# Reading token rows back, and loading attention weights, one stage earlier

### Which function is being tuned?

```python
def reference(...):
    h = _L0_tok_ref(x, ...)          # 3 Haar levels, each band weighted, 3 Haar levels back
    h = jnp.concatenate([h, _L0_txt_ref(x_txt, ...)], axis=1)      # (16, 256 + 32, 256)
    h = h + _L0_attn_ref(_layernorm(h, axis=-1), Wq, bq, Wk, bk, Wv, bv, Wo, bo)
    h = h + _L0_ffn_ref(_layernorm(h, axis=-1), ...)               # latent attention, 8 experts
    h = h + _L1_attn_ref(_layernorm(h, axis=-1), L1_attn_U)
    h = h + _L1_ffn_ref(_layernorm(h, axis=-1), ...)               # 16 experts
    return h

def _L0_attn_ref(x, Wq, bq, Wk, bk, Wv, bv, Wo, bo):   # 16 heads of 64, Wq, Wk, Wv: 256 x 1024
    pattern = jnp.einsum('bhid,bhjd->bhij', k, q) * scale
    prob = jax.nn.softmax(pattern, axis=-2)
    out = jnp.einsum('bhis,bhid->bhsd', prob, v)
    return concat @ Wo + bo
```

### Which lines change?

The tile `h` is there from the start. In `stage_front`, SyncE reads each quarter of `h` back from `h0` once its four groups of stores have landed (and, for the first, once all text rows are stored), behind the issue of the next group's stores. The last quarter is read back behind its own stores, and nothing in `stage_front` waits for it to land. The buffer `raw` holds four blocks, and the first four (Wq and Wk) are loaded in `stage_front`, behind its own weights. The two blocks of Wv are loaded in `stage_attention`, behind the biases and `wo`, the second one when the first has landed. The output of the dot products that nobody reads goes into `out_rows`, and the text rows are computed in place, which makes the two tiles `scratch` and `text_out` unnecessary.

```diff
--- before.py
+++ after.py
@@ -146,7 +146,7 @@
     coarse = sb("coarse", [128, NI, 32], F32)
     back = [sb(f"back{lv}", [128, 512 >> 2 * lv], F32) for lv in range(2)]
     vv = sb("vv", [128, 512], F32)
-    scratch = sb("scratch", [128, 3 * 512], F32)
+    scratch = out_rows[:, 0].rearrange("p r o -> p (r o)")

     w_band = [sb(f"w_band{lv}", [128, 3, (512 >> 2 * lv) * 3], F32) for lv in range(3)]
     w_app = sb("w_app", [128, 32], F32)
@@ -163,7 +163,6 @@
     lora = sb("lora", [128, 4, 8], F32)
     lora_t = sb("lora_t", [8, 4, 128], F32)
     lora_b = sb("lora_b", [8, D], F32)
-    text_out = sb("text_out", [128, 4, D], F32)
     p_sum = pb("p_sum", [128, BANK], F32)
     p_lora_t = pb("p_lora_t", [128, BANK], F32)
     p_lora = pb("p_lora", [128, 4, BANK], F32)
@@ -193,13 +192,25 @@
                     sp.dma_start(w_band[lv][32 * m:32 * m + 32], src).then_inc(weights_in, 16)
             for m in range(4):
                 sp.dma_start(w_app[32 * m:32 * m + 32], A["L0_tok_Wa"].rearrange("(p q) k -> p (q k)", p=32)).then_inc(weights_in, 16)
+            for i, (name, k) in enumerate(ATTENTION_WEIGHTS[:AHEAD]):
+                sp.dma_start(keep["raw"][:, i], rows_of(A["L0_attn_" + name])[:, k]).then_inc(keep["raw_in"], 16)
+
+            def load_back(t):
+                sp.wait_ge(rows_out[t % 2], 16 * 4 * (t // 2 + 1))
+                n = NT // NI
+                sp.dma_start(keep["h"][:, t * n:t * n + n], h0.rearrange("(n p) d -> p n d", p=TR)[:, t * n:t * n + n])\
+                  .then_inc(keep["h_in"][t], 16)
+
             for t in range(NI):
                 sp.wait_ge(rows_done, t + 1)
                 for m in range(4):
                     sp.dma_start(h0_img[4 * t + m, 0:IMG].rearrange("(p r) d -> p r d", r=8),
                                  out_rows[32 * m:32 * m + 32, t % 2]).then_inc(rows_out[t % 2], 16)
-            for u in range(2):
-                sp.wait_ge(rows_out[u], 16 * 4 * (NI // 2))
+                if t == 1:
+                    sp.wait_ge(text_stored, 16 * 16)
+                if t:
+                    load_back(t - 1)
+            load_back(NI - 1)

         @block.scalar
         def _(act):
@@ -213,7 +224,7 @@
             act.wait_ge(text_done, 4)
             for q in range(4):
                 for m in range(4):
-                    act.dma_start(h0_img[4 * q + m, IMG:S], text_out[32 * m:32 * m + 32, q]).then_inc(text_stored, 16)
+                    act.dma_start(h0_img[4 * q + m, IMG:S], text[32 * m:32 * m + 32, q]).then_inc(text_stored, 16)
             act.wait_ge(text_stored, 16 * 16)

         @block.gpsimd
@@ -354,8 +365,12 @@
                     dve.wait_ge(lora_full, 1)
                     dve.wait_ge(text_in, 64)
                     for q in range(4):
-                        dve.scalar_tensor_tensor(out=text_out[:, q], in0=p_lora[:, q, 0:D], scalar=2.0, in1=text[:, q],
+                        dve.scalar_tensor_tensor(out=text[:, q], in0=p_lora[:, q, 0:D], scalar=2.0, in1=text[:, q],
                                                  op0=ALU.mult, op1=ALU.add).then_inc(text_done, 1)
+
+
+ATTENTION_WEIGHTS = [(name, k) for name in ("Wq", "Wk", "Wv") for k in range(KD)]
+AHEAD = 4


 class Heads:
@@ -793,7 +808,7 @@
     k_t = sb("k_t", [128, 2, 2, 2, S], F32R)
     v = sb("v", [TR, 2, 2, NJ, 4, 2, HD], F32R)
     o_t = sb("o_t", [128, 4, S], F32)
-    raw = sb("raw", [128, 2, E], F32)
+    raw, raw_in, h_in = keep["raw"], keep["raw_in"], keep["h_in"]
     banks = [pb(f"ring{i}", [128, BANK], F32) for i in range(5)]


@@ -850,13 +865,12 @@
     turned_x = Tally(sem("turned_x"), KD, KD)
     xn_done = Tally(sem("xn_done"), NJ, NJ)
     norm = Norm(sem, sb, "ln1", ahead=1)
-    h_in = [sem(f"h_in{i}") for i in range(4)]
     zero = sb("zero_rows", [128, 1, D], F32)
     zero_done, xs_zeroed = sem("zero_done"), sem("xs_zeroed")
     w_in, raw_high, raw_low = (sem("attn_" + n) for n in ("w_in", "raw_high", "raw_low"))
-    raw_in = [sem(f"attn_raw_in{u}") for u in range(2)]
     v_zeroed, consts, bq_done = sem("v_zeroed"), sem("attn_consts"), sem("bq_done")
-    raws = [(name, w, k, scale) for name, w, scale in (("Wq", wq, HD ** -0.5), ("Wk", wk, 1.0), ("Wv", wv, 1.0)) for k in range(KD)]
+    scaled = {"Wq": (wq, HD ** -0.5), "Wk": (wk, 1.0), "Wv": (wv, 1.0)}
+    raws = [(*scaled[name], k) for name, k in ATTENTION_WEIGHTS]

     def full_v(g, i):

@@ -871,21 +885,16 @@

         @block.sync
         def _(sp):
-            h0 = keep["h0"].rearrange("(n p) d -> p n d", p=TR)
-            n = NT // 4
-            sp.dma_start(h[:, 0:n], h0[:, 0:n]).then_inc(h_in[0], 16)
-            blocks = [rows_of(A["L0_attn_" + name])[:, k] for name, w, k, scale in raws]
-            for i in range(2):
-                sp.dma_start(raw[:, i], blocks[i]).then_inc(raw_in[i], 16)
             for t, name in ((bq, "bq"), (bk, "bk"), (bv, "bv")):
                 sp.dma_start(t[:, :], column(A["L0_attn_" + name], 128), allow_slow_non_contiguous=True).then_inc(w_in, 16)
             sp.dma_start(wo[:, :, :], rows_of(A["L0_attn_Wo"])).then_inc(w_in, 16)
             sp.dma_start(bo[:, :], A["L0_attn_bo"].partition_broadcast(1)).then_inc(w_in, 16)
-            for i in range(2, len(raws)):
-                sp.wait_ge(raw_low, i - 1)
-                sp.dma_start(raw[:, i % 2], blocks[i]).then_inc(raw_in[i % 2], 16)
-            for i in range(1, 4):
-                sp.dma_start(h[:, i * n:(i + 1) * n], h0[:, i * n:(i + 1) * n]).then_inc(h_in[i], 16)
+            for i in range(AHEAD, len(raws)):
+                sp.wait_ge(raw_low, i - AHEAD + 1)
+                if i > AHEAD:
+                    sp.wait_ge(raw_in, 16 * i)
+                name, k = ATTENTION_WEIGHTS[i]
+                sp.dma_start(raw[:, i % AHEAD], rows_of(A["L0_attn_" + name])[:, k]).then_inc(raw_in, 16)
             sp.wait_ge(zero_done, 1)
             xs = keep["xs"].rearrange("(n p) d -> p n d", p=128)
             some = 5
@@ -930,9 +939,9 @@

         @block.scalar
         def _(act):
-            for i, (name, w, k, scale) in enumerate(raws):
-                act.wait_ge(raw_in[i % 2], 16 * (i // 2 + 1))
-                act.activation(w[:, 0, k], raw[:, i % 2], ACT.Copy, scale=scale).then_inc(raw_high, 1)
+            for i, (w, scale, k) in enumerate(raws):
+                act.wait_ge(raw_in, 16 * max(i + 1, AHEAD))
+                act.activation(w[:, 0, k], raw[:, i % AHEAD], ACT.Copy, scale=scale).then_inc(raw_high, 1)
             act.wait_ge(w_in, 16 * 5)
             act.activation(bq[:, :], bq[:, :], ACT.Copy, scale=HD ** -0.5).then_inc(bq_done, 1)
             act.wait_ge(bq_done, 1)
@@ -1116,9 +1125,9 @@
                 return parts

             prepare(lambda j: h[:, j:j + 1], at_first)
-            for i, (name, w, k, scale) in enumerate(raws):
+            for i, (w, scale, k) in enumerate(raws):
                 dve.wait_ge(raw_high, i + 1)
-                dve.scalar_tensor_tensor(out=w[:, 1, k], in0=raw[:, i % 2], scalar=scale, in1=w[:, 0, k].bitcast(F32),
+                dve.scalar_tensor_tensor(out=w[:, 1, k], in0=raw[:, i % AHEAD], scalar=scale, in1=w[:, 0, k].bitcast(F32),
                                          op0=ALU.mult, op1=ALU.subtract).then_inc(raw_low, 1)
             dve.wait_ge(zero_done, 1)
             for parity in range(2):
@@ -2988,9 +2997,12 @@
             "ys": nc.dram_tensor("ys", [32 * 384, D], F32).ap(),
             "out": out,
         }
+        keep["h"] = big("h")
+        keep["raw_in"] = sem("attn_raw_in")
+        keep["h_in"] = [sem(f"h_in{i}") for i in range(4)]
+        early = ExitStack()
+        keep["raw"] = early.enter_context(nc.sbuf_tensor("raw", [128, AHEAD, 1024], F32))
         for stage in STAGES:
-            if stage is stage_attention:
-                keep["h"] = big("h")
             if stage is stage_latent:
                 keep["rows"] = big("rows")
             if stage is stage_distance:
@@ -3005,6 +3017,9 @@
                 sb = lambda name, shape, dt: here.enter_context(nc.sbuf_tensor(name, shape, dt))
                 pb = lambda name, shape, dt: here.enter_context(nc.psum_tensor(name, shape, dt))
                 stage(nc, A, keep, stage_sem, sb, pb)
+
+            if stage is stage_attention:
+                early.close()

             nc.clear_and_free_semaphores(stage_sems)
             nc.all_engine_barrier()
```

### What does the profiler show before the change?

One profiled execution on the slowest core, in us unless ns is written; L12 is line 12 of the kernel. 1 busy time (PEld: TensorE's weight loads), 2 busy tenths in 40 slices (PEclk: granted clock), 3 DMA queues, 4 the chain that ended last, 5 costly groups with the idle time before them and its releaser, 6 DMA issues. The chain is left out here.

```text
span 4200.7 us, 85856 instructions
## 1 busy us (share of the span) xinstructions
PE 3592.7 (86%) x26342; PEld 3190.5 (76%) x26342; DVE 2746.4 (65%) x6611; ACT 2261.7 (54%) x5774; POOL 1306.3 (31%) x1915
## 2 busy tenths in 40 slices
PE   0299999999999969999999996997666279999989
PEld 0298888889898857777777775996444179999989
DVE  8577777777777766666666665774444654565556
ACT  0288888888888845555555554663222033444433
POOL 0143444434443420222222223222554162000044
PEclk9999999999999979999999998997777589999999
DMA  3633333333333310000000003662100020334333
GB/s 80 156 93 87 87 89 95 90 87 87 88 92 87 87 48 1 11 11 11 6 11 11 11 6 110 196 193 91 28 28 22 0 68 26 123 117 122 100 108 91
DMA packets 195475, 300.21 MB, mean 71 GB/s; under 512 B 29155, under 2 KB 130564, under 8 KB 194386
## 3 DMA queue, kind: packets, MB, share of 16 engines
q0 software_dynamic: 77088, 168.92, 15.4%
q1 hardware_dynamic: 116434, 129.99, 10.0%
q10 hardware_dynamic: 1888, 0.54, 0.1%
HBM read 124.04 MB, written 94.63 MB: 52 GB/s over the span
## 5 line engine op out<-in xcount | busy, mean ns | idle before, releaser
L477 POOL TENSOR_SCALAR attn_prob<-attn_prob,attn_inv_sum 96x288 f32<-96x288 f32 x259 | 258.9, 1000 | 734.7 <-DVE attn_inv_sum L496 734.7
L618 ACT ACTIVATE lat_prob<-lring,lat_neg_max 96x96 f32<-96x96 f32 (+2 forms) x795 | 275.3, 413 | 391.6 <-DVE lat_neg_max L651 391.6
L446 ACT ACTIVATE attn_prob<-ring,attn_neg_max 96x288 f32<-96x288 f32 x777 | 374.7, 488 | 118.1 <-DVE attn_neg_max L490 116.3
L651 DVE TENSOR_REDUCE lat_neg_max<-lring 96x1 f32<-96x96 f32 (+2 forms) x795 | 235.0, 346 | 151.9 <-PE lring L574 150.0
L490 DVE TENSOR_REDUCE attn_neg_max<-ring 96x1 f32<-96x288 f32 x777 | 305.4, 444 | 9.4 <-PE ring L404 4.1
L591 PE MATMUL lat_p_o<-lat_prob_t,lv 96*32 96x288 f32 (+2 forms) x1578 | 306.7, 331 | 0.0
L916 POOL DMA_DIRECT2D k_t<-k_of_pair x524 | 275.5, 537 | 81.1 <-DVE k_of_pair L1099 48.4
L404 PE MATMUL ring<-k_t,q_t 128*96 128x288 f32 x1554 | 273.2, 310 | 5.0 <-DVE q_t L1099 2.2
L573 PE MATMUL lring<-lk_t,lq_t 128*96 128x96 f32 (+2 forms) x1590 | 265.4, 292 | 7.2 <-DVE arr_logits L1654 4.1
L1958 ACT ACTIVATE ex_act<-ex_p_g 128x384 f32<-128x384 f32 (+1 forms) x256 | 123.2, 481 | 274.0 <-PE ex_p_u L126 190.3
L119 DVE TENSOR_TENSOR attn_prob_t<-attn_p_t,attn_prob_t 96x864 fp32r<-96x864 f32 x257 | 267.7, 1042 | 0.0
(11 more groups left out here) (473 smaller groups left out, 11566.3 us busy)
## 6 DMA issues: line engine op xcount, KB each, us to landing
k_t<-k_of_pair POOLq DMA_DIRECT2D x524, 144.0 KB, 3.0
xs<-zero_rows SPq DMA_DIRECT2D x64, 640.0 KB, 3.3
ex_raw<-in_L_ffn_ew POOLq DMA_DIRECT2D x48, 512.0 KB, 4.3
ex_x<-xs SPq DMA_DIRECT2D x32, 384.0 KB, 5.8
ys<-ex_y SPq DMA_DIRECT2D x32, 384.0 KB, 2.6
ex_x<-xs SPq DMA_DIRECT2D x32, 360.0 KB, 5.4
ys<-ex_y SPq DMA_DIRECT2D x32, 360.0 KB, 4.7
sh_x<-rows SPq DMA_DIRECT2D x32, 288.0 KB, 3.6
```

What stands on the lines that cost most here:

```text
L446: act.activation(self.prob[:, hd % 2, j], self.scores(hd, j), ACT.Exp, bias=self.neg_max[:, hd % 2, j:j + 1], accum_out=self.row_sum[:, hd ...
L477: pool.tensor_scalar(p, p, self.inv_sum[:, hd % 2, 2:3], None, ALU.mult).then_inc(self.scaled2.sem, 1)
L618: act.activation(self.prob[:, hd % 2, self.row[j]:self.row[j] + TR * (j + 1)], self.place(hd, j), ACT.Exp, bias=self.neg_max[:, hd % 2, j: ...
```

### How long did it take before?

| | |
|---|---|
| median of 3 runs | 4204.7 us (4202.97 to 4213.38) |
| the profiled execution | 4202.28 us, its span 4200.7 us |
| TensorE busy | 3592.7 us, 86% of the span |
| VectorE busy | 2746.4 us, 65% |
| ScalarE busy | 2261.7 us, 54% |
| mean granted clock of TensorE | 0.942 of full speed |

### What happened to the run time?

About level: a run takes 0.29% less time than it did.

The changed kernel took 4193.04 us (median of 20 executions, 4190.59 to 4211.38). The kernel before took 4207.51 us (median of 20, 4200.27 to 4216.74). That is a ratio of 0.9971, 95% interval 0.9961 to 0.9981, which is 8.0 to 16.4 us less. The lowest times of the two lie 9.7 us apart, the profiled spans 8.5 us (4200.7 and 4192.2). The busy time of TensorE is the same, 3591.7 us against 3592.7, so idle time was removed and no work.

What follows compares the result with a forecast made beforehand. The prediction took TensorE to be idle for lack of operands at the attention stage's start, held by two chains, weight blocks and rows. 8.5 + 5.3 - 0.3 = 13.5 us off 4204.7 gave 4191 us, range 4184 to 4200.

Steps and rivals of the forecast that it cites:

- the first term: Start of the attention stage: the last block of Wv reaches ScalarE at 158.2 us instead of 166.70, 8.5 us less.
- The wait for rows: Attention stage, second projection: VectorE's wait for the last three quarters of h goes, 183.16 to 177.85 us, 5.3 us less.
- The stage border: End of the wavelet stage: loads of h run beside its last stores, counted as 0.3 us lost.
- The rival of the prediction: Wavelet stage end: 4.6 MB of extra loads delay last stores and biases, gain used up, 4206 us; no separate chance given.
- The blocks of Wv: Attention stage start: two blocks remain behind biases and wo, first at 154.5 us, last at 158.2 instead of 166.70.
- The failed step: SyncE's queue at the attention stage start: bo issued by 149.5 us instead of 150.92, with less ahead of it.

### Why was the prediction nearly right, and where it missed?

The prediction was 13.5 us less, 4191 us, with a range of 4184 to 4200: 8.5 us from the first projection coming sooner, 5.3 us from a wait of VectorE that falls away, less 0.3 us at the stage border. The median of 20 executions was 4193.04 us. The direction and the range held; the first term was about twice what the trace shows, and that the total came near all the same is in part luck.

The terms used here: the token rows `h` come back from DRAM in four quarters of 1152 KB, and the weights Wq, Wk and Wv in two blocks of 512 KB each. Behind the start of the attention stage SyncE issues the three bias loads, `wo` (1 MB), `bo` and the two blocks of Wv, in this order and in one queue.

**The main cause of the measured gain.** TensorE starts its attention loop 9.31 us sooner in the trace (first scores at 179.28 us instead of 188.59), and at the end of the stage the gain is 9.38 us. It has two parts. The first projection comes 4.04 us sooner, because four of the six weight blocks and the first rows are there when the stage begins; and VectorE's wait of 9.27 us for the last rows is gone, which shortens the way from the first projection to the second by 5.27 us. The two parts of the change need each other: with the rows alone moved the scores came 1.28 us sooner, with the weights alone 5.41 us, together 9.31, more than the sum of 6.69. (At the end of the stage it is 1.53, 4.09 and 9.38 us.) Moved alone, the rows pushed the weight blocks back in the queue (the first one to 153.77 us from 148.69), and the first projection 4.00 us with them. With four blocks already loaded there was less left to push.

**The wait for rows: right.** Forecast 5.3 us, measured 5.27. (TensorE's second projection, without the wait, was put at 177.85 us, "176.75 and 1.05", which add up to 177.80; the rest is 0.05 us until TensorE starts.)

**The stage border: right.** The last stores were not delayed by the loads beside them. The attention stage starts at 140.05 us instead of 139.93, 0.12 us where 0.3 was counted. The rival of the prediction, that the loads delay the last stores and the bias loads so much that the gain is used up, was half true: the stores kept their time, the bias loads did not.

**The blocks of Wv: mis-sized.** Forecast 8.5 us, measured 4.04. The failed step was the assumption that the bias loads, `wo` and `bo` would be issued sooner, by 149.5 us, "with less ahead of them". They were out at 152.73, later than in the kernel before (150.92). That is 3.2 us of the missing 4.5; 1.4 us are the first block of Wv, below. The change takes two weight blocks (1 MB) out of the queue at the stage border, but it puts a second quarter of the rows (1.15 MB) in: the third quarter is issued only behind the last stores, the fourth behind their landing. The DMA view of the kernel before for 139 to 150 us, in 40 slices of 0.275 us (busy tenths, then GB/s):

```profile
DMA  0000000548899699999999999999989999899999
GB/s 0 0 0 0 0 0 0 71 112 223 287 309 223 168 298 328 302 205 201 212 194 197 205 235 279 268 205 290 313 268 372 402 432 432 357 417 255 54 11 7
```

of the changed kernel:

```profile
DMA  7799999999999999999999999999999999999953
GB/s 205 261 298 305 287 264 182 209 201 227 212 257 257 209 190 190 190 201 242 205 209 194 209 205 227 197 205 194 216 190 212 264 242 187 133 86 77 73 87 50
```

and of the kernel with the fourth quarter behind Wv:

```profile
DMA  4688999999999999999961000001599446999999
GB/s 101 201 257 302 313 276 261 268 212 194 209 209 194 194 257 257 181 98 46 26 26 12 7 15 1 1 1 1 4 18 78 108 104 156 331 372 302 339 402 372
```

In the changed kernel two quarters keep the DMA engines busy until about 148 us. With the fourth quarter held back the bulk is through at about 144 us, between four and five microseconds sooner, the bias loads took 5.4 us instead of 11.5, and the first projection came at 162.75 us instead of 168.46, 5.71 us sooner. So the traffic of the rows is what the missing gain went to.

It is not a matter of bytes alone. Before the change, one quarter and two blocks stood ahead of the biases, 2.2 MB, all of it issued after 139.93. In the changed kernel the third quarter was on its way since 135.59, so that less was left at the border. From 139 to 149 us the two kernels moved about the same, 2.19 MB before and 2.14 MB after, though the DMA engines of the kernel before stood idle for the first 2 us of it. It caught up with the two weight blocks, which went at 357 to 432 GB/s from 147.3 to 148.9 us; the rows in their place went at a mean of 218 GB/s from 140 to 148 us. Behind the bulk, SyncE was done with the issue of the biases at 149.73 before, within 1 us, and at 151.57 in the changed kernel, some 3 us later, while the last rows trickled in at 113 GB/s and less. Why the rows are slower and end so slowly was not tested.

Loading the biases a stage earlier, with the rows left in the queue, brought the blocks of Wv forward by 2.5 us only, though SyncE was done with `bo` 9 us sooner: a block of 512 KB issued at 145.58 us was taken at 156.62, behind rows and `wo` that were issued before it. In the changed kernel the first bias load was issued at 140.05 us, yet of its element-sized packets (under 512 bytes) only 16 moved before 148 us, and 707 in the microsecond after that, when the rows were through. The Trainium skill says in DMA: Bandwidth & Descriptors, section Queues, rings and completion order, that each DMA engine consumes the descriptors of a ring in order. The trace agrees with that.

The first block of Wv also took 6.4 us behind `bo` instead of the 5 forecast. It shares the queue with `wo`: with `wo` and `bo` put behind both blocks, the first one came 3.8 us sooner. The second block then follows 3.51 us later (forecast 3.7), since it is issued only when the first has landed. With a semaphore of its own, and no such wait, the first projection came 2.46 us sooner. The two blocks share one semaphore, so the kernel lets the first land before it issues the second. The Trainium skill has the rule for it in DMA: Bandwidth & Descriptors, section Why a DMA increments its semaphore by 16 and not by 1: two transfers in flight need a semaphore each. No run here shows what happens without the wait and without the second semaphore.

**The total came out near the forecast with a term half as large.** The sum with the measured terms is 4.04 + 5.27 = 9.31 us (the 0.12 us at the border is in the first term). That lies inside the interval of the measured ratio, 8.0 to 16.4 us, and agrees with the distance of the lowest times, 9.7 us. The 14.5 us between the medians are more than the trace accounts for. Later stages vary from execution to execution with the granted clock, by amounts of this size: of the 20 executions of the changed kernel, the five above 4201 us had a mean granted clock of 0.936 to 0.939, the other fifteen 0.940 to 0.943. Nothing ties the remaining 5 us to the change; where they come from stays open. The forecast also started from a median of three, 4204.7 us; from the median of 20, 4207.51, the same sum gives 4194.0. It gave a chance of 0.57 to a gain of over 0.3%; the ratio of 0.9971 lies just short of that, and its interval, 0.9961 to 0.9981, reaches to both sides of it.

### What carries over to other kernels?

A load moved ahead of a stage pays only if it is out of the queue before the stage needs the next one: count what is still in the queue at the border, and for how long it will keep the queue at the rate that such a load really has, not what was taken out of the code there. Here 1.15 MB of rows took the place of 1 MB of weights, at little more than half the rate. Moving the rows alone was worth 1.28 us, and holding back the one quarter that nobody needed soon brought the first projection forward by 5.71 us. For a gain of a quarter per cent, read a mark in the trace behind the changed stage; the time of one execution of an unchanged kernel varied by more than that.

### What did the runs show of the hardware that was not expected?

The unchanged latent attention took 1046.8, 1048.2, 1048.5, 1050.7, 1052.0, 1055.5, 1059.4 and 1061.9 us in the eight profiled executions. In the two longest the granted clock was 0.93 between 1700 and 1900 us, in the next, with 1055.5, 0.96 between 2100 and 2300; in the other five each of these stretches had 0.99 or 1.00. That is a spread of 15 us, larger than the whole effect studied here.

From the second projection to the first scores the kernel took 5.43 us before and after the change, but 4.49, 4.28 and 4.04 us in three of the experiments (own semaphore, last quarter late, `wo` late). The first matmul of the second projection took 0.40 us there and 0.61 us in the others, for the same shape. So 0.9 to 1.4 us of what these three gained at the first scores came from faster matmuls and not from the loads. The granted clock does not tell them apart: it was 1.00 over the slower matmuls of the second projection in the changed kernel (173.85 to 176.60 us), and 0.84, 0.93 and 1.00 over the faster ones of these three. What made them faster was not tested.

The three bias loads of 4 KB, laid out as 1024 single elements each, held SyncE's issue for 5.4 us with one quarter of the rows ahead of them, and for 11.5 us with most of two.

Rows and weights do not load at one rate. The rows moved at a mean of 218 GB/s from 140 to 148 us in the changed kernel. `wo`, in packets of the same 1 KB, moved at a mean of 373 GB/s from 149 to 151 us in the kernel with only the weights early. The packet size is therefore not the reason, and the reason was not tested.
